# Tokens of incomplete expert pairs, listed by expert, run in tiles 28 to 55 and summed pair by pair

### Which function is being tuned?

```python
x = x + _L0_conv_ref(_ln_c(x), ...)          # two 3x3 convolutions, batch norms, 4-bit levels
t = _to_tokens(x)
# per token, on flat = _ln_t(t):
logits = flat @ router_w.T
topk_probs, topk_idx = jax.lax.top_k(softmax(logits), 2)
gates = topk_probs / (sum(topk_probs) + 1e-09)
h = silu(flat @ w1.T) * (flat @ w3.T)        # for each chosen expert
out = sum over the two experts of gate * (h @ w2.T)
x = _from_tokens(t + out)
```

### Which lines change?

The lists by expert are made in another way: GpSimd scatters pad rows behind each region, SyncE loads the rest of each pair into SBUF (three loads a tile, from tile 14), and GpSimd scatters blocks of four rows from there into both lists. The apart tiles become tiles 28 to 55; the whole tiles that do not fit ahead of them follow as tiles 56 to 67. An apart tile stores its gated results contiguously in DRAM (`yrest`); its usual two indirect additions go to unused rows. For each of the 28 pairs, SyncE later loads the two results of its tokens, VectorE adds them, and GpSimd adds the sums to the output, in the tiles that `FINISH` lists: one or two pairs in each of 22 tiles from 38 to 66. The address table for tiles 28 to 67 is made and turned in tile 24.

```diff
+    after = lambda b: (7 * (b + 1) + 2) // 2 if b < E - 1 else NG0
+    FINISH, at_ = {}, 0.0
+    for g_, (a_, b_) in sorted(enumerate([(a, b) for a in range(E) for b in range(a + 1, E)]), key=lambda t: t[1][::-1]):
+        at_ = max(at_ + 1 / 1.2, G0 + after(b_) + 2.0)
+        FINISH.setdefault(min(int(at_), NT), []).append((g_, G0 + after(b_)))
...
+            def loop(first, last, apart):
+                with eng.Fori(first // 4, last // 4) as four:
+                    for v in range(4):
+                        tile(4 * four + v, v, apart)
             for j in range(FULL[0]):
                 tile(j, j % 4, (0, 0), first=j == 0)
-            with eng.Fori(first_loop, NF // 4 - 1) as four:
-                for v in range(4):
-                    tile(4 * four + v, v, (0, 0))
+            loop(FULL[0], G0 - 4, (0, 0))
             for v in range(4):
-                tile(NF - 4 + v, v, (0, 1 if v == 3 else 0))
-            with eng.Fori(NF // 4, NT // 4 - 1) as four:
-                for v in range(4):
-                    tile(4 * four + v, v, (1, 1))
+                tile(G0 - 4 + v, v, (0, 1 if v == 3 else 0))
+            loop(G0, G1 - 4, (1, 1))
             for v in range(4):
-                tile(NT - 4 + v, v, (1, 1), last=v == 3)
+                tile(G1 - 4 + v, v, (1, 0 if v == 3 else 1))
+            loop(G1, NT - 4, (0, 0))
+            for v in range(4):
+                tile(NT - 4 + v, v, (0, 0), last=v == 3)
...
+            lists = (DUMMY + TH - REST) // TH
+            sp.dma_start(xs[REST:DUMMY + TH, :].rearrange("(n p g) c -> p n g c", p=128, g=2),
+                         pad_rows[:, 0:2, :].unsqueeze(1).broadcast_to([128, lists, 2, ROW])).then_inc(dummy_out, 16)
...
-            def pad(at, top):
-                end = sp.value_load(at, min_val=0, max_val=top - TH)
-                sp.dma_start(xs[bass.ds(end, TH), :].rearrange("(p g) c -> p g c", g=2), pad_rows[:]).then_inc(pad_out, 16)
-            def gather_rests(step):
-                if step < 2:
-                    if step == 0:
-                        sp.wait_ge(ends_rdy, 1)
-                    for g in range(NG // 2 * step, NG // 2 * step + NG // 2):
-                        pad(end_map[0:1, g:g + 1], REST)
-                    return
-                r = step - 2
-                if r == 0:
-                    sp.wait_ge(rest_rdy, 1)
-                    sp.wait_ge(pad_out, 16 * NG)
-                else:
-                    sp.wait_ge(rest_out, 16 * E * r)
-                for e in range(E):
-                    if r == E - 1:
-                        pad(rest_map[0:1, 0, e, r:r + 1], DUMMY)
-                        continue
-                    src = sp.value_load(rest_map[0:1, 1, e, r:r + 1], min_val=0, max_val=REST - TH)
-                    dst = sp.value_load(rest_map[0:1, 0, e, r:r + 1], min_val=REST, max_val=DUMMY - TH)
-                    sp.dma_start(xs[bass.ds(dst, TH), :], xs[bass.ds(src, TH), :]).then_inc(rest_out, 16)
+            def load_rest(g):
+                src = sp.value_load(load_map[0:1, 0, g:g + 1], min_val=0, max_val=REST - TH)
+                half = slice(64 * (g % 2), 64 * (g % 2) + 64)
+                sp.dma_start(rest_rows[half, g // 2, :], xs[bass.ds(src, TH), :].rearrange("(p g) c -> p (g c)", g=4)
+                             ).then_inc(rest_in[g // 4], 16)
+            def store_gated(j):
+                sp.wait_ge(gated_rdy, j - G0 + 1)
+                k = j - G0
+                if k:
+                    sp.wait_ge(gated_out, 16 * k)
+                sp.dma_start(yrest[2 * TH * k:2 * TH * (k + 1), :].rearrange("(t p q) r -> p t (q r)", t=2, q=2),
+                             gated[j % GR].rearrange("p (t q) r -> p t (q r)", t=2)).then_inc(gated_out, 16)
+            fin = [0]
+            def load_finish(j):
+                for g, stored in FINISH.get(j, ()):
+                    n = fin[0]
+                    fin[0] += 1
+                    if n >= 2:
+                        sp.wait_ge(fin_rdy, n - 1)
+                    else:
+                        sp.wait_ge(dummy_out, 48)
+                    sp.wait_ge(gated_out, 16 * (stored - G0))
+                    for i in range(2):
+                        src = sp.value_load(load_map[0:1, 1 + i, g:g + 1], min_val=0, max_val=NU * TH)
+                        sp.dma_start(fin_in[n % 2][:, i, :, :],
+                                     yrest[bass.ds(src, TH), :].rearrange("(p g) r -> p g r", g=2)
+                                     ).then_inc(fin_rows[n % 2], 16)
...
-            for j in range(2, NF):
+            for j in range(2, NT):
                 if j == FULL[0]:
                     scattered(NS)
                     sp.wait_ge(tmap_rdy, 2)
-                load_rows(j, j % 2)
+                if j == G0:
+                    sp.wait_ge(tmap_rdy, 4)
+                    sp.wait_ge(lists_out, 16 * 2 * COLS)
+                if G0 <= j < G1:
+                    load_rows_apart(j, j % 2)
+                else:
+                    load_rows(j, j % 2)
                 load_weights(j, j % 2)
-                if FULL[0] <= j < FULL[0] + E + 2:
-                    gather_rests(j - FULL[0])
-            sp.wait_ge(tmap_rdy, 3)
-            sp.wait_ge(pad_out, 16 * (NG + E))
-            with sp.Fori(NF // 2, NT // 2) as pair_:
-                j = 2 * pair_
-                for u in range(2):
-                    load_rows_apart(j + u, u)
-                    load_weights(j + u, u)
+                if j == 14:
+                    sp.wait_ge(load_rdy, 1)
+                    sp.wait_ge(pad_out, 64)
+                for g in range(3 * (j - 14), min(3 * (j - 13), NG)) if j >= 14 else ():
+                    load_rest(g)
+                if G0 <= j - 4 < G1:
+                    store_gated(j - 4)
+                load_finish(j - 1)
+            load_finish(NT - 1)
+            load_finish(NT)
 
             for v in range(4):
-                sp.wait_ge(y_out[v], 32 * (NF // 4))
-            sp.wait_ge(y_apart, 64 * (NT - NF))
+                sp.wait_ge(y_out[v], 32 * (NT // 4))
+            for u in range(2):
+                sp.wait_ge(fin_out[u], 32 * (NG // 2))
...
-            def add_y(j, g, done):
-                nc.gpsimd.indirect_dma_start(
-                    out, bass.IndirectOffsetOnAxis(ap=dest_all[:, j, g:g + 1], axis=0),
-                    yrow[j % RING][:, g, :], None, compute_op=ALU.add).then_inc(done, 16)
+            def scatter_pads():
+                wait_apart(pool, pad_rdy, 1)
+                for u in range(2):
+                    wait_apart(pool, scat[u], NS // 2 * 16 * GH)
+                for i in range(4):
+                    nc.gpsimd.indirect_dma_start(
+                        xs, bass.IndirectOffsetOnAxis(ap=pad_row[0:128 if i < 3 else 64, i:i + 1], axis=0),
+                        pad_rows[0:128 if i < 3 else 64].rearrange("p g r -> p (g r)"), None).then_inc(pad_out, 16)
+            def scatter_lists(c):
+                if c == 0:
+                    wait_apart(pool, block_rdy, 1)
+                    wait_apart(pool, dummy_out, 48)
+                if c % 2 == 0:
+                    wait_apart(pool, rest_in[c // 2], 64)
+                for i in range(2):
+                    nc.gpsimd.indirect_dma_start(
+                        xs_by_four, bass.IndirectOffsetOnAxis(ap=block_row[:, i, c:c + 1], axis=0),
+                        rest_rows[:, c, :], None, bounds_check=DUMMY // 4 - 1, oob_is_err=False).then_inc(lists_out, 16)
 
             def scatter_y(j, v):
                 wait_apart(pool, yr_sb, j + 3)
                 if j >= 4:
                     wait_apart(pool, y_out[v], 32 * (j // 4))
                 for g in range(2):
-                    add_y(j, g, y_out[v])
-            def scatter_y_apart(j):
-                wait_apart(pool, yr_sb, j + 3)
-                for half in range(2):
-                    if j > NF or half:
-                        wait_apart(pool, y_apart, 64 * (j - NF) + 32 * half)
-                    for g in range(2):
-                        add_y(j, 2 * half + g, y_apart)
-            rows_done = 0
-            for j in range(NF):
+                    nc.gpsimd.indirect_dma_start(
+                        out, bass.IndirectOffsetOnAxis(ap=dest_all[:, j, g:g + 1], axis=0),
+                        yrow[j % RING][:, g, :], None, compute_op=ALU.add).then_inc(y_out[v], 16)
+            def finish(n):
+                u = n % 2
+                wait_apart(pool, fin_rdy, n + 1)
+                if n >= 2:
+                    wait_apart(pool, fin_out[u], 32 * (n // 2))
+                for g in range(2):
+                    nc.gpsimd.indirect_dma_start(
+                        out, bass.IndirectOffsetOnAxis(ap=fin_at[:, u, g:g + 1], axis=0),
+                        fin_sum[u][:, g, :], None, compute_op=ALU.add).then_inc(fin_out[u], 16)
+            rows_done, cols_done, fins_done = 0, 0, 0
+            wait_apart(pool, slot_rdy, 1)
```

(235 more changed lines are left out.)

72 lines of the change are left out of this document (37 added, 35 removed).

### Where does the old version spend its time?

How to read it: one execution, slowest core, us unless ns; L and a number is a source line. 1 busy time by engine, 2 the same in 40 slices (tenths; PEclk the granted TensorE clock), 3 DMA queues, 4 the chain that set the end, 5 groups by cost and what they waited for, 6 DMA issues and landing times.

```text
span 1087.3 us, 20602 instructions
## 1 busy us (share of the span) xinstructions
PE 790.5 (73%) x6011; PEld 562.1 (52%) x6011; DVE 574.0 (53%) x1593; ACT 434.0 (40%) x923; POOL 465.3 (43%) x369
## 2 busy tenths in 40 slices
PE   9899678759897563655689999999999999400000
PEld 6545456526675342433467777777777777200000
DVE  6975677867775432323366776666666666200000
ACT  6254464514443121221245555666666666200000
POOL 4500467752777121121124333445444444555555
PEclk9899898989999687786899999999999999755555
DMA  7600011116663433333365656666666666111211
GB/s 224 114 7 20 34 64 64 67 38 200 169 163 87 139 92 92 107 82 114 94 171 160 157 153 177 171 161 169 179 166 160 181 173 156 11 12 11 12 10 12
DMA packets 100141, 118.80 MB, mean 109 GB/s; under 512 B 39408, under 2 KB 74480, under 8 KB 100080
## 3 DMA queue, kind: packets, MB, share of 16 engines
q1 hardware_dynamic: 64880, 102.89, 29.5%
q0 software_dynamic: 35200, 15.23, 13.2%
HBM read 96.03 MB, written 21.75 MB: 108 GB/s over the span
## 4 chain that ended last, share of the span: by engine, by line
PE 49%; SPq 14%; issue 12%; DMA 10%; DVE 8%; POOL 5%; ACT 1%; DVEq 0%; POOLq 0%; ACTq 0%
PE bank L1462 23%; PE bank L1477 13%; DMA out<-conv_all,dest_all 4%; POOL out L535 4%; SPq L429 3%; PE bank L1350 3%; DMA out<-result_rows,dest_all 2%; DMA out<-squares,dest_all 2%; SPq L427 2%; SPq L428 2%; PE bank L1368 2%; PE bank L1444 2%; SPq L406 1%; SPq L407 1%; POOL pair_rows L530 1%
## 5 line engine op out<-in xcount | busy, mean ns | idle before, releaser
L1462 PE MATMUL bank<-xT,w 64*128 64x256 f32 x1496 | 265.9, 405 | 97.4 <-DVE conv_all L1201 96.8
L1201 DVE TENSOR_TENSOR conv_all<-conv_all,bank 128x512 f32<-128x512 f32 x340 | 230.9, 686 | 151.2 <-ACT conv_all L712 150.8
L712 ACT ACTIVATE conv_all<-bank 128x512 f32<-128x512 f32 x340 | 203.1, 597 | 239.5 <-PE bank L1462 239.3
L535 POOL DMA_INDIRECT out<-conv_all,dest_all x104 | 162.4, 1561 | 250.5 <-DVE conv_all L1228 136.1
L1462 PE MATMUL bank<-xT,w_second 64*128 64x256 f32 x1496 | 245.1, 392 | 0.0
L1462 PEld LDWEIGHTS bank<-xT,w 64*128 64x128 f32 x1496 | 153.0, 195 | 152.3 <-DVE conv_all L1201 103.6
L1462 PEld LDWEIGHTS bank<-xT,w_second 64*128 64x128 f32 x1496 | 164.9, 197 | 17.7
L530 POOL DMA_INDIRECT pair_rows<-y_and_rows,slot_all x128 | 126.2, 986 | 109.3 <-DVE slot_all L1004 71.2
L1477 PE MATMUL bank<-conv_all,w 128*64 128x256 f32 x680 | 161.6, 385 | 1.4 <-DVE tile_map L1079 1.4
L1477 PE MATMUL bank<-conv_all,w_second 128*64 128x256 f32 x680 | 161.6, 385 | 0.0
L535 POOL DMA_INDIRECT out<-squares,dest_all x48 | 74.7, 1556 | 135.0 <-DVE squares L1228 83.7
(11 more groups left out here) (243 smaller groups left out, 906.2 us busy)
## 6 DMA issues: line engine op xcount, KB each, us to landing
w<-in_w SPq DMA_DIRECT2D x68, 384.0 KB, 3.0
w_second<-in_w SPq DMA_DIRECT2D x68, 384.0 KB
w<-in_w2t SPq DMA_DIRECT2D x68, 192.0 KB
w_second<-in_w2t SPq DMA_DIRECT2D x68, 192.0 KB
conv_all<-pair_rows SPq DMA_DIRECT2D x100, 68.0 KB, 1.9
x_all<-in_x SPq DMA_DIRECT2D x8, 512.0 KB, 4.3
x_all<-y_and_rows POOLq DMA_DIRECT2D x16, 256.0 KB, 3.9
out<-x_all SPq DMA_DIRECT2D x8, 512.0 KB, 2.7
```

The source lines that it names most:

```text
L535: nc.gpsimd.indirect_dma_start(out, bass.IndirectOffsetOnAxis(ap=dest_all[:, j, g:g + 1], axis=0), yrow[j % RING][:, g, :], None, compute_ ...
L712: nc.scalar.activation(sbuf[k % 3], h1_ps[k % 3][:], ACT.Silu).then_inc(silu_rdy, 1)
L1201: V.tensor_tensor(hbuf[k], sbuf[k % 3], h3_ps[k % 3][:], ALU.mult).then_inc(mul_rdy, 1)
L1462: ins = mm(ps[k % 3][:, TH * of:TH * of + TH], wbuf[of][u][half, cols], xT[u][half, tokens], start=True, stop=True)
```

### How long did it take before?

| before | |
|---|---|
| median of 3 runs | 1086.42 us (1084.57 to 1091.18) |
| the profiled execution, its own time | 1089.33 us |
| its span in the trace | 1087.3 us |
| busy: PE (TensorE), DVE (VectorE), ACT (ScalarE), POOL (GpSimd) | 73%, 53%, 40%, 43% |
| last wait of the SyncE queue, for the additions to land | 166.4 us |
| DMA, mean over the span | 109 GB/s |

### Did it help?

The kernel now needs 12.0% less time.

| | before | changed |
|---|---|---|
| median | 1088.80 us (4 runs) | 958.50 us (4 runs, 956.50 to 961.63) |
| ratio, with its 95% interval | 1 | 0.8798 [0.8736, 0.8859] |
| span of the profiled execution | 1087.3 us | 955.5 us |
| busy: PE, DVE, ACT, POOL | 73%, 53%, 40%, 43% | 84%, 64%, 45%, 51% |
| last waits of the SyncE queue, for additions to land | 166.4 us | 26.1 us |

The change saves 130 us. It was forecast to save 220, and the time lies far above the range.

What follows compares the result with a forecast made beforehand. TensorE was taken as full from tile 12 at 8.28 us a tile once both waits go: 933 - 108 = 825, plus 12 for the end is 837, plus 30 for added work about 867; predicted 866 us, range 840 to 900.

Steps and rivals of the forecast that it cites:

- The late tiles no longer end in a serial tail of additions: After the last tile, GpSimd's additions each waiting for the last landing (935 to 1087 us) go; an estimated 12 us remain.
- The 11 tiles held by the copies lose about 108 us, and this is gained: In tiles 10 to 21, SyncE's copies and late weights made 11 tiles take 199.3 us; about 108 us lost there go.
- Without the two waits the kernel would take 837 us: Whole kernel: TensorE ends near 933 - 108 = 825 us, plus 12 us for last additions, landing and closing waits.
- VectorE waits at a sum for the additions of the sum two before, which GpSimd issues behind the tile's own; near 10 us for that round: At sums of pairs: some 4 issues of 1.55 us and 3.1 us to land, near 10 us against a tile of 8.28.
- Single sums cost 1 to 2 us a tile, a tile with a doubled one several us, and all added work 30 us: Single sums about 1 to 2 us a tile in tiles 53 to 66, doubled ones several us each; 30 us for everything added.
- SyncE's added loads are covered by the same 30 us: SyncE's added loads were put in the 30 us on the path for all added work, with no size of their own.
- The turned table, pads and list blocks: The turned table was put in the 30 us for all added work; the forecast gave it no size of its own.

### Why was the prediction wrong: the added sums cost 106 us, not a part of 30?

**Main cause of the measured outcome.** The kernel became faster because two waits that left TensorE idle are gone. Without SyncE's DRAM-to-DRAM copies the kernel before falls from 1094.6 to 983.2 us, and without the serial additions of the late tiles as well to 834.2 us: 111.5 and 149.0 us, 260 in all. It became only 130 us faster because the added sums of pairs give 106 us back: the changed kernel without them takes 852.3 us, with them 958.5. Of these 106 us, 70.3 come from having just two buffers for the sums: with four, and nothing else changed, the kernel takes 888.2 us. With four buffers and every sum one tile later it takes 874.1 us, and 21.8 us of the 106 are left. Another 18 us go to the additions at the end and the making of the new lists. The last 6 us lie in the kernel before, which took 1088.8 us beside the changed kernel and 1094.6 us beside the kernels without copies.

- *The late tiles no longer end in a serial tail of additions.* Right. TensorE's idle stretch at the end fell from 152 to 15 us; the tail was taken as 12 us after the last tile, and from that tile's closing addition at 941.6 to the end it is 13.9 us.
- *The 11 tiles held by the copies lose about 108 us, and this is gained.* Right. In the trace they take 96.6 us where they took 199.3, a gain of 102.7 us; with the copies taken out of the kernel before it is 111.5.
- *Without the two waits the kernel would take 837 us.* Near, and in part by luck. With the copies and the late tiles' additions taken out of the kernel before, it takes 834.2 us. But that kernel has no additions left at its end, for which the prediction had counted 12 us. In the changed kernel without sums this end is 10.7 us longer, so the like figure is about 845 us.
- *VectorE waits at a sum for the additions of the sum two before, which GpSimd issues behind the tile's own; near 10 us for that round.* The mechanism is right, and so is its length: in the stall behind tile 48 GpSimd's first issue starts at 721.39 us and the sum's second addition lands at 729.99, 8.6 us later, after GpSimd had been waiting for the tile's results.
- *Single sums cost 1 to 2 us a tile, a tile with a doubled one several us, and all added work 30 us.* This is the step that failed, by the size of the doubled ones. The single sums away from them cost little, as said: tiles 54 to 56, 59 to 61 and 64 to 66 took at most 2.2 us over 8.28, half a microsecond in the mean. But around a doubled sum VectorE comes to the next sum when the round that it must wait for has only just begun: at the first sum of the tile after it (46, 49, 53, 58, 63), or already at the second of the two (57, 62). VectorE then waits 7 to 9.2 us, and TensorE waits nearly as long (8.50 us behind tile 48) and is then granted half the clock for 5.6 us. These seven tiles each cost about 10 us, 68.9 us in all, and so two of the doubled sums cost about 19 us each. With four buffers the same seven tiles take 8.3 to 10.2 us.
- *SyncE's added loads are covered by the same 30 us.* Also too low, as they were given no size of their own. Five tiles in which two sums' results, or the first ones, are loaded cost 27.2 us: SyncE waits for a store that it issued just before, and issues two or four loads of about 1.1 us each ahead of the next tile's rows. Starting the sums a tile later took 12.0 us off the time; four such tiles still took 10.4 to 12.2 us, with the loads alone ahead of the rows.
- *The turned table, pads and list blocks.* They were in the same 30 us, and they are what that term would have covered: the changed kernel without sums takes 852.3 us, against 834.2 us for the kernel before without copies and late additions. That is 18.1 us, but 10.7 us of it are the additions at the end, which the second kernel does not make and the prediction had in its 837. By the traces tile 37 closes 9.6 us later in the first kernel. Some 8 us of this lie in tile 12 (13.9 us against 8.7) and in tile 24, where the tables are made (11.1 us against 8.3).

In sum: 834 + 18 + 106 = 958 us, where the prediction had 837 + 30 = 867. With the 11 us of additions at the end put where the prediction had them, that is 845 in place of 837 and 114 in place of 30. That the sums are not heavy by themselves is shown by the kernel with four buffers and the later start: it makes them all and takes 874.1 us, 8 us from the forecast.

### What carries over to other kernels?

When an in-order engine waits for a DMA of some steps back, count the whole round (the issues queued ahead on the issuing engine, its own issues, the landing) and compare it with the shortest distance between two such steps in the schedule, not with the mean; two more buffers gave 70 us here. Work that has slack, as a sum of earlier results or its loads, should not stand in one queue ahead of work on the critical path, as the next tile's products or row loads.

### What did the runs show of the hardware?

- A gap of 8.50 us in TensorE's work was followed by 5.6 us at a granted clock of 0.50, and the tiles in which VectorE waited 8.7 to 9.2 us grew by 9.6 to 11.4 us. In the kernel with four buffers and the later start the clock stayed at 0.99 over the same tiles.
- A SyncE load with an address from memory cost about 1.1 us of its queue, of which reading the address takes 0.58 us with the gaps (its longest pieces are 0.26 and 0.16) and the longest piece of the issue 0.34 us. Four of them ahead of a tile's rows were enough to delay TensorE.
- An accumulating indirect DMA of 128 rows cost GpSimd 1.55 us and took 3.0 to 5.3 us to land in the chain of waits of the changed kernel. In the kernel before, a pair of them with the wait for its landing came every 5.7 us. The Trainium skill (DMA: Bandwidth & Descriptors, Rules for kernel authors) says that an accumulating DMA needs a wait for an earlier one that touches the same bytes; no run here tried the late additions without their waits. Sums made on VectorE first, so that each token is added once, let the additions follow each other without that wait: with four buffers GpSimd issued them in long stretches back to back, 0.30 us apart.
